# A recommender tower with other orders on ScalarE, GpSimd and SyncE, and one subtraction per chunk moved to VectorE

## The diff under test

- ScalarE, first half: in each chunk `relu12` of the chunk before now comes behind `take_near`, then `pairs_hi` ahead of `hidden_hi`, and `take_chunk` behind the first layer's relu; before, `relu12` of the chunk itself, which waits for VectorE's last addition of that chunk, and `take_chunk` stood at the end.
- `rest_out` goes from GpSimd's list to VectorE's, behind half 9 in the first half of the program, behind half 7 in the second. GpSimd multiplies the pair tiles (`product_out`) ahead of `hidden_lo`.
- VectorE and TensorE: the first layer's matmuls behind half 3 (before half 4, no longer before half 5), its addition behind half 6, not 8, its transposition behind half 8, not 10; the transposition of the second layer's output behind half 3, not 1.
- SyncE: the store of x0 comes ahead of the store of the second layer's output. Six staging slots for weights, not four. The loads of `w2` come ahead of the first pair loads of the third layer.
- Between the layers ScalarE and GpSimd have their splitting of `w2` cut in other places (those parts of the diff are left out here).

```diff
@@ -37,7 +37,7 @@
 TOP_IN = 3 * O + 16
 M1, M2 = 512, 256
 KT1 = -(-TOP_IN // P)
-NSLOT = 4
+NSLOT = 6
 
 
 def group_cols(g):
@@ -126,7 +126,12 @@
 
         def slot(layer, s):
             k = s % NSLOT
-            first = k * n_slot if k < 2 else (at_far if layer else at_x0 + D * XE) + (k - 2) * n_slot
+            if k < 2:
+                first = k * n_slot
+            elif layer:
+                first = at_gath + (k - 2) * n_slot
+            else:
+                first = at_x0 + D * XE + (k - 2) * n_slot if k < 4 else at_out + (k - 4) * n_slot
             return area[:, first:first + n_slot]
 
         def stage(layer, g):
...
@@ -377,6 +383,7 @@
                 elif layer:
                     wait_split(sp, 0, NG - 1)
                     sp.wait_ge(p0_lo_done, NCH)
+                    sp.wait_ge(x0_row, 2 * NCH)
                 arrived = raw_in[(layer * NSEQ + s) % NSLOT]
                 sp.dma_start(to[:, 0, :], w[0:GA, cols]).then_inc(arrived, 16)
                 for j in range(3):
...
@@ -429,13 +436,15 @@
 
                 sp.wait_ge(z0t_stored[u], uses(i, u, 64))
                 wait(sp, po_lo_done, i - 1)
+                wait(sp, hT_lo, 2 * (i - 1))
                 read_h(i, i, u)
 
             def ahead(c, u):
-                if not isinstance(c, int) or c >= 1:
+                if has(c + 3):
+                    store_x0t(c + 3, 1 - u)
+                if c >= 1:
                     store_z1t(c - 1, 1 - u)
                 if has(c + 3):
-                    store_x0t(c + 3, 1 - u)
                     load_far(c + 3, 1 - u)
                 if has(c + 2):
                     store_z0t(c + 2, u)
@@ -458,6 +467,7 @@
             load_far(1, 1)
             store_x0t(2, 0)
             load_far(2, 0)
+            wait_split(sp, 0, NG - 1)
             store_z0t(0, 0)
             load_h1(0, 0)
             store_z0t(1, 1)
@@ -465,17 +475,21 @@
             for c in range(NCH - 2):
                 ahead(c, c % 2)
 
-            store_z1t(NCH - 3, 1)
-            for u in range(2):
-                sp.wait_ge(z1t_stored[u], 64 * (NCH // 2 - 1))
-                load_h(NCH + u, u)
             for k in range(NOG):
                 load_out(w2, b2, 1, k)
-            for g in range(NG):
+            for g in range(NSLOT - NOG):
                 load_group(w2, 1, g)
-            store_z1t(NCH - 2, 0)
+            sp.wait_ge(z1t_stored[0], 64 * (NCH // 2 - 1))
+            load_h(NCH, 0)
+            store_z1t(NCH - 3, 1)
+            sp.wait_ge(z1t_stored[1], 64 * (NCH // 2 - 1))
+            load_h(NCH + 1, 1)
+            for g in range(NSLOT - NOG, NG):
+                load_group(w2, 1, g)
+                if g == 8:
+                    store_z1t(NCH - 2, 0)
+                    load_h(NCH + 2, 0)
             store_z1t(NCH - 1, 1)
-            load_h(NCH + 2, 0)
             load_h(NCH + 3, 1)
 
             wait_split(sp, 1, NG - 1)
...
@@ -538,17 +553,16 @@
             sum0(1)
             steps = 12
             for c in range(NCH - 1):
+                product_out(pool, nc.gpsimd, c + 1, (c + 1) % 2)
                 hidden_lo(c + 1, (c + 1) % 2)
-                product_out(pool, nc.gpsimd, c + 1, (c + 1) % 2)
-                if c >= 1:
-                    sum12(1, c - 1, c - 1)
                 b, d = c // D + 1, c % D
                 if b < NBLK and d < steps:
                     if d == 0:
                         wait(pool, x0_row, 2 * c)
                     for f in range(F * d // steps, F * (d + 1) // steps):
                         gather(b, f)
-                rest_out(pool, nc.gpsimd, c + 1, (c + 1) % 2)
+                if c >= 1:
+                    sum12(1, c - 1, c - 1)
                 if has(c + 3):
                     product0(pool, nc.gpsimd, c + 3)
                 if has(c + 2):
...
@@ -686,25 +695,26 @@
 
             def step1(c):
                 u = c % 2
-                hidden_hi(c + 1, 1 - u)
                 if has(c + 3):
                     take_near(c + 3, 1 - u)
+                if c >= 1:
+                    relu12(c - 1)
                 pairs_hi(c + 1, 1 - u)
+                hidden_hi(c + 1, 1 - u)
                 if has(c + 2):
                     take_z0(c + 2)
                     relu0(c + 2)
+                if has(c + 4):
+                    take_chunk(c + 4)
                 if has(c + 3):
                     product_hi(c + 3, 1 - u)
                 take_zo(c + 1, 1 - u)
-                relu12(c)
-                if has(c + 4):
-                    take_chunk(c + 4)
 
             def step2(c, u):
+                relu12(NCH + c - 1)
+                pairs_hi(NCH + c + 1, 1 - u)
                 hidden_hi(NCH + c + 1, 1 - u)
-                pairs_hi(NCH + c + 1, 1 - u)
                 take_zo(NCH + c + 1, 1 - u)
-                relu12(NCH + c)
 
             round_weights(0, 0, NSEQ)
             take_chunk(0)
...
@@ -840,12 +851,14 @@
 
             def step1(c, u):
                 def between(q):
-                    if q == 1 and (not isinstance(c, int) or c >= 1):
+                    if q == 3 and (not isinstance(c, int) or c >= 1):
                         turn1(c - 1, 1 - u)
+                    if q == 6 and has(c + 2):
+                        z0_add(c + 2)
                     if q == 8 and has(c + 2):
-                        z0_add(c + 2)
-                    if q == 10 and has(c + 2):
                         turn0(c + 2, u)
+                    if q == 9:
+                        rest_out(dve, nc.vector, c + 1, 1 - u)
                     if q == 12:
                         take_x0(c + 1, 1 - u, c + 1)
                 for pos in range(NU):
@@ -855,13 +868,15 @@
                 n = NCH + c
 
                 def between(q):
+                    if q == 7 and not final:
+                        rest_out(dve, nc.vector, n + 1, 1 - u)
                     if q == 12 and not final:
                         take_x0(n + 1, 1 - u, c + 1)
                 for pos in range(NU):
                     scale_unit(2, n, u, ALONE, pos, between)
 
             def split_due(g):
-                return 17 + 3 * g // 2
+                return 18 + 3 * g // 2
 
             def pair_step(layer, order, n, first, hooks):
                 def between(q):
@@ -904,18 +919,25 @@
             step1(NCH - 3, 1)
 
             def between_closing(q):
-                if q == 1:
+                if q == 3:
                     turn1(NCH - 3, 1)
+                    rest_out(dve, nc.vector, NCH - 1, 1)
+                if q == 16:
+                    rest_out(dve, nc.vector, NCH, 0)
+                if q == 31:
+                    rest_out(dve, nc.vector, NCH + 1, 1)
                 if q == 6:
                     take_x0(NCH - 1, 1, NCH - 1)
-                if q == 24:
+                if q == 26:
                     turn1(NCH - 2, 0)
                     take_x0(NCH, 0, 0)
 
             def between_opening(q):
-                if q == 1:
+                if q == 3:
                     turn1(NCH - 1, 1)
                     take_x0(NCH + 1, 1, 1)
+                if q == 20:
+                    rest_out(dve, nc.vector, NCH + 2, 0)
                 if q == 27:
                     take_x0(NCH + 2, 0, 2)
 
@@ -978,7 +1000,7 @@
                         turn_x0(c + 3, 1 - u)
                     if q == 4 and isinstance(c, int) and c == 0:
                         outer(0)
-                    if q == 5 and has(c + 2):
+                    if q == 4 and has(c + 2):
                         layer0(c + 2)
                     if q == 12:
                         outer(c + 1)
@@ -1028,7 +1050,7 @@
                 u, k = CLOSING[q // 2]
                 if q == 6:
                     outer(NCH - 1)
-                if q == 28:
+                if q == 24:
                     outer(NCH)
                 if k == 0:
                     pe.wait_ge(hT_lo, 2 * (NCH - 2 + u) + 2)
```

More of the change, by code:

```diff
@@ L136, in stage_out @@
             return slot(layer, k).rearrange("p (t o) -> p t o", o=O)
-        assert at_x0 + D * XE + 2 * n_slot <= at_out and at_far + 2 * n_slot <= at_x0
+        assert at_x0 + D * XE + 2 * n_slot <= at_out and at_gath + 4 * n_slot <= at_x0 and 2 * n_slot <= n_out
         at_wt2 = KT1 * M1
@@ L422, in load_h @@
             def load_h(n, u):
-                wait(sp, po_lo_done, n - 1)
+                sp.wait_ge(hT_lo, 2 * (n - 1))
+                sp.wait_ge(po_lo_done, n - 1)
                 read_h(n, n - NCH, u)
@@ L487, in _ @@
                 sp.wait_ge(z1t_stored[u], 64 * (NCH // 2))
-            over_pairs(sp, NCH + 4, 2 * NCH, load_h)
+            for n in range(NCH + 4, 2 * NCH):
+                load_h(n, n % 2)
             sp.wait_ge(top_act, 7)
@@ L566, in split_w2 @@
                         split_lo(nc.gpsimd, 1, s - NOG).then_inc(w_lo_done, 1)
-            split_w2(0, NOG + 3)
+            product_out(pool, nc.gpsimd, NCH, 0)
+            split_w2(0, NOG + 7)
             hidden_lo(NCH, 0)
```

(33 more changed lines are left out.)

## The program it belongs to

```python
x0 = x = h = e                      # e: [512, 39, 16], gathered from 39 tables
for W, b in ((W0, b0), (W1, b1), (W2, b2)):      # W0: [200, 39, 39]; W1, W2: [200, 39, 200]
    z = einsum('bfd,bgd,ofg->bod', x0, h, W) + b[None, :, None]
    h = relu(z)
    xs.append(h)
z = concatenate(xs, axis=1).sum(axis=2)          # [512, 600]
h = concatenate([z, dense_ctx], axis=1)
h = relu(h @ W_top1 + b_top1)                    # 616 -> 512
h = relu(h @ W_top2 + b_top2)                    # 512 -> 256
y = h @ W_top3                                   # 256 -> 1
```

## The kernel as it stood

| what | before |
|---|---|
| PE, DVE, ACT, POOL busy over the span | 91%, 71%, 21%, 53% |
| PE busy, 0 to 120 us | 41.76 of 120 us |
| PE busy, 250 to 600 us | 315.66 of 350 us |
| PE busy, 600 to 1000 us | 360.56 of 400 us |
| PE busy, 1000 to 1400 us | 367.48 of 400 us |
| PE busy, 1400 to 1500 us | 83.61 of 100 us |
| PE busy, 1500 to 1560 us | 41.29 of 60 us |
| PE busy, 1800 to 2100 us | 299.23 of 300 us |
| DVE busy, 1800 to 2100 us | 240.45 of 300 us |
| L319 `rest_out` on POOL, 127 of them, mean | 2975 ns |
| L319 `rest_out` on DVE, the one of chunk 0 | 1494 ns |
| L795 transposition on DVE, mean | 399 ns |

### One profiled run, no edit

One profiled execution on the slowest core, in us unless ns is written; L12 is line 12 of the kernel. 1 busy time (PEld: TensorE's weight loads), 2 busy tenths in 40 slices (PEclk: granted clock), 3 DMA queues, 4 the chain that ended last, 5 costly groups with the idle time before them and its releaser, 6 DMA issues.

```text
span 2667.6 us, 45850 instructions
## 1 busy us (share of the span) xinstructions
PE 2426.0 (91%) x11792; PEld 2083.1 (78%) x11792; DVE 1901.8 (71%) x5521; ACT 549.1 (21%) x1188; POOL 1418.3 (53%) x1015
## 2 busy tenths in 40 slices
PE   0788999889899998999998789999999999999999
PEld 0677777777777777888887578888888888888885
DVE  4566666666676666666766777888777778877784
ACT  4222222222222222222221411111111111111111
POOL 6576665666656666555554634444444444444441
PEclk9999999999999999999999899999999999999999
DMA  6333333333233333333333442112222211222210
GB/s 172 69 69 70 68 70 71 72 70 68 65 76 71 69 69 69 68 71 73 69 70 84 128 88 47 45 41 44 47 47 47 47 43 42 46 47 47 47 36 1
DMA packets 422061, 169.76 MB, mean 64 GB/s; under 512 B 145922, under 2 KB 421392, under 8 KB 422009
## 3 DMA queue, kind: packets, MB, share of 16 engines
q1 hardware_dynamic: 417017, 167.96, 28.0%
q0 software_dynamic: 4992, 1.29, 0.6%
HBM read 149.95 MB, written 19.17 MB: 63 GB/s over the span
## 4 chain that ended last, share of the span: by engine, by line
PE 75%; POOL 10%; issue 6%; DVE 4%; ACT 2%; DMA 1%; SPq 1%; DVEq 0%; ACTq 0%; POOLq 0%
PE y_ps L969 14%; PE y_ps L972 14%; PE y_ps L970 14%; PE y_ps L971 14%; PE zo_ps L956 10%; PE zo_ps L957 4%; POOL area L507 4%; DVE acc L829 3%; POOL area L315 3%; POOL po_lo L319 3%; PE z_ps L945 2%; PE z_ps L946 1%; DVE z_sum L839 1%; PE xa_ps L933 1%; ACT area L629 1%
## 5 line engine op out<-in xcount | busy, mean ns | idle before, releaser
L829 DVE SCALAR_TENSOR_TENSOR acc<-y_ps,x,acc 128x200 f32<-128x200 f32 x4736 | 1651.8, 416 | 633.1 <-PE y_ps L972 611.4
L969 PE MATMUL y_ps<-w_hi,hT 128*128 128x500 f32 (+1 forms) x2048 | 801.6, 391 | 11.2 <-DVE acc L829 7.9
L970 PE MATMUL y_ps<-w_hi,hT 128*128 128x500 f32 (+1 forms) x2048 | 786.5, 384 | 0.0
L972 PE MATMUL y_ps<-w_st,hT 126*128 126x500 f32 (+1 forms) x2048 | 786.3, 384 | 0.0
L971 PE MATMUL y_ps<-w_lo,hT 128*128 128x500 f32 (+1 forms) x2048 | 784.9, 383 | 0.0
L513 POOL TENSOR_TENSOR hT<-h_raw,hT 128x128 fp32r<-128x128 f32 x128 | 59.8, 467 | 911.6 <-ACT hT L672 911.6
L956 PE MATMUL zo_ps<-w_out,po_hi 117*128 117x400 f32 (+1 forms) x1280 | 407.0, 379 | 53.3 <-POOL po_lo L319 50.7
L969 PEld LDWEIGHTS y_ps<-w_hi,hT 128*128 128x128 f32 x2048 | 389.9, 190 | 75.1 <-DVE acc L829 11.9
L971 PEld LDWEIGHTS y_ps<-w_lo,hT 128*128 128x128 f32 x2048 | 385.6, 188 | 70.4
L972 PEld LDWEIGHTS y_ps<-w_st,hT 126*128 126x128 f32 x2048 | 385.6, 188 | 69.6
L970 PEld LDWEIGHTS y_ps<-w_hi,hT 128*128 128x128 f32 x2048 | 390.5, 191 | 57.8
(11 more groups left out here) (89 smaller groups left out, 1574.1 us busy)
## 6 DMA issues: line engine op xcount, KB each, us to landing
area<-z_turned SPq DMA_DIRECT2D x384, 195.0 KB
area<-x_turned SPq DMA_DIRECT2D x64, 409.5 KB
z_turned<-z_turn SPq DMA_DIRECT2D x512, 28.0 KB, 1.6
h_raw<-z_turned SPq DMA_DIRECT2D x128, 64.0 KB
h_raw<-z_turned SPq DMA_DIRECT2D x384, 21.0 KB
area<-w_dram SPq DMA_DIRECT2D x38, 200.0 KB
near_out<-x_turned SPq DMA_DIRECT2D x128, 58.5 KB
area<-w_dram SPq DMA_DIRECT2D x114, 65.6 KB
```

What stands on the lines that cost most here:

```text
L829: nc.vector.scalar_tensor_tensor(out=to, in0=part, scalar=scale, in1=to if f >= 2 else zo_sb[:, u, f * O:(f + 1) * O], op0=ALU.mult, op1=A ...
L969: nc.tensor.matmul(y, hT[:, u, 0, :], w_hi[:, cols], start=True, stop=False)
L970: nc.tensor.matmul(y, hT[:, u, 1, :], w_hi[:, cols], start=False, stop=False)
L972: nc.tensor.matmul(y, hT[0:RS, u, 2, :], w_st[0:RS, cols], start=False, stop=True).then_inc(y_done, 1)
```

## Expected

TensorE was taken to bound the kernel. Winning 1.66 + 0.38 - 1.1 = 0.94 us a chunk gave 57 us over 60 chunks, plus 13 between the layers: 2664 - 57 - 13 = 2594; predicted 2592 us, range 2545 to 2625.

## Timing with the edit

The edit cost 0.99% of the run time.

The changed kernel takes 2691.8 us (median of 4 runs, 2684.13 to 2696.39); the kernel before, timed beside it, 2665.22 us. The ratio is 1.0099, 95% interval 1.0065 to 1.0134: slower by 1%. I had forecast 2592 us.

A forecast was written before the change was run, and what follows sets the result against it.

The forecast's parts named there:

- The wait for the shifted window: First half: TensorE's 86.1 us wait for shifted embeddings, 1.66 us in each of 52 chunks, was to go.
- The other terms: Second half: nothing won, TensorE being busy; between the layers: earlier `w2` loads save some 13 us of 35 idle.
- The new wait of 1.1 us a chunk: First half: `outer` waits about 1.1 us a chunk for VectorE's subtraction, done 3.83 us after half 8.
- the lower bound: Whole kernel: if pair tiles land early and VectorE lags less, the new wait vanishes; time near 2545 us.
- The rival I named: First half: late pair rows delay `pairs_hi` and VectorE, `outer` waits 2.6 us, 2685 us; chance of slower 0.05.

## Afterwards

### Why the prediction was wrong

The main cause of the measured outcome: in the first half of the program `rest_out`, the subtraction that makes the pair tiles' low part, stands on VectorE behind half 9, too late for TensorE, which needs it ahead of half 12. With that one call back on GpSimd and all else of the change kept, the kernel takes 2501.67 us and not 2691.8 (there it stands ahead of the gathers, before the change it stood behind them). So the call costs 190 us and eats a gain of 163 us from the rest. 117 of the 190 us come from its collision with GpSimd: with the product for the first layer held back until the subtraction was done, and the call left where it is, the kernel took 2574.76 us. The other 73 are close to the wait that is left even so, 1.2 us in each of some 60 chunks. (A chunk is 16 half units of matmuls on TensorE; `outer` is the group of 20 matmuls that needs the low part.)

- **The wait for the shifted window goes: right.** It was 86.1 us between 250 and 1400 us and is absent after.
- **The other terms: a little low.** For the second half of the program, where TensorE was busy 299.23 of 300 us, I gave no gain, and it won 10.5 us: a chunk took 17.2 and 17.5 us in turn before and takes 17.15 us after, so a busy share of 99.7% did not mean that nothing could be won. Between the layers I gave 13 us, and it won 20.6.
- **The new wait of 1.1 us a chunk: the step that failed.** I summed VectorE's way from half 8 to the end of the subtraction as 0.40 + 1.05 + 1.49. The order of events was right, the last term was mis-sized. 1.49 us was the duration of the single `rest_out` that VectorE had done before, at the start, when GpSimd was not in its way. In its new place it falls on GpSimd's product for the first layer (2.1 us), and between 250 and 1400 us it takes 2.55 us at the median and up to 3.3. TensorE then waits 2.1 us a chunk. With that product held back until the subtraction was done, the subtraction took 1.48 us, the wait was 1.2 us, nearly as I had counted it, and the kernel took 2574.76 us, 17 us under my forecast of 2592; the two terms above that were a little low come to 18.
- **The price of an idle microsecond: missing.** I took a wait as costing its own length. Before, TensorE's idle time in a chunk came mostly as 1.66 us in one place, and its clock seldom fell: 0.99 was granted on average from 250 to 1400 us, and `outer` took over 3.5 us in 5 of 53 chunks. After, it comes as one wait of 1.1 to 3.0 us, 2.1 on average, and in 32 of 50 chunks the granted clock falls to 0.50 in the 20 matmuls behind it (0.95 on average from 250 to 1400 us). Over all 50 chunks they take 3.97 us on average and not 3.11. That is 0.86 us a chunk. The two misses account for the first half: over the 56 chunks from 4 to 60 I had counted on winning 53 us, and 48 were lost, 101 us apart; the longer wait is 58 us (56 x 1.04) and the slower `outer` 48 (56 x 0.86), together 5 more than the whole. Six matmuls that nobody needs, put into the wait, gave 68 us back and kept the clock up, at 1.00 from 250 to 1300 us and not 0.95: `outer` took 3.10 us.
- **A slip in the lower bound.** I put the time without any new wait near 2545 us. By the same terms, 2664 less 60 x 2.04 and less 13, it is 2529. With the subtraction on GpSimd, where no new wait arose, the kernel took 2501.67 us.
- **The rival I named** had `outer` waiting 2.6 us because the pair rows landed late. The forecast of 2685 us that went with it is near the measured 2691.8 by luck: the wait is 2.1 us and not 2.6, the slower `outer`, which that sum did not have, made up for it, and the reason was another, for rounding was over well before. In the changed kernel the high part is ready 5.6 to 9.2 us ahead of the subtraction's start in chunks 3 to 60. GpSimd's longer waits for those rows cost nothing; it had become idle enough to be early.

The traces show the collision from both sides. In the changed kernel the subtraction that began 0.52 us into a 2.09 us product took 2.92 us, and the GpSimd addition that took 0.62 us before took 1.86; where the subtraction began first, it took 1.47 us and the product 3.43. VectorE's multiply-adds, which read PSUM and one SBUF tensor, did not collide: in the kernel before, between 250 and 1400 us, those onto `acc` took 415 ns at the median where GpSimd's arithmetic ran all the while (1007 of them) and 417 where none of it ran (760), and GpSimd's 53 subtractions took 2921 to 2994 ns among them. The warning stood in the trace of before as well, at the start, where VectorE makes two low parts for the first layer, of one shape (117x896): the one at 67.75 us, with no GpSimd arithmetic beside it, took 1.09 us, and the one at 75.22 us, 0.29 us into GpSimd's product (74.93 to 77.00), took 2.73. So it was to be read there that moving this one subtraction to VectorE turns work that did not collide where it stood into work that can.

What stays open: how much each of the other orders won; and when a long wait brings the clock down: of the 46 waits of 1.6 us or more in chunks 3 to 60, 10 had no slow `outer` behind them, one of 2.67 us among these. Between the profiled executions without and with the six matmuls, 57 us apart, `outer` accounts for 49, and the rest was not traced.

### What to carry to other kernels

When a call moves to another engine, price it beside what the other engines do at that moment (here GpSimd, at work on SBUF), not by a lone instance from a quiet stretch: 2.55 us at the median, not 1.49. Read how long the data had been ready at the new place: here 5.6 us or more, which said that the call could stand two halves earlier, worth 133 us. And price TensorE's idle time by the length of the single wait: two short waits and one long wait of the same sum were not the same, since the clock fell mostly behind the long one (not always: 36 of 46).

### What was not expected of the hardware

- A 117x1280 subtraction on VectorE takes 1.48 us alone and up to 3.3 us in the first half's steady stretch when GpSimd works on SBUF beside it. It is no even sharing: in the chunk shown (1067 us) it ended about 1.35 us after the product it had met, which took 2.09 us, no longer than the 2.12 us it takes at the median where it was held back until the subtraction was done.
- In the changed kernel, among chunks 3 to 60, `outer` took 3.02 us in all 12 chunks where the wait ahead of it was under 1.6 us, and over 4 us in 36 of the 46 others. In the chunk shown the clock fell, from 1.00 to 0.50, some 1.3 us after work had been taken up again.
- Useless work made the kernel faster: 6 added matmuls of 500 columns in each chunk, 2691.8 to 2623.6 us.
- The same collision struck a second instruction, the addition that closes a chunk, which also has both inputs in SBUF. GpSimd's product of the pair tiles, now at the head of its chunk, falls on it: 366 to 368 ns before, over 400 ns in 35 of 51 chunks after (first line before, second after, 250 to 1400 us). It cost little, for VectorE had made up the time by half 9 in most chunks (46 of the 52 from 6 to 57).

```profile
L839 DVE TENSOR_TENSOR z_sum<-acc x52: 366/366/368, 273.0 to 1383.7; 128x200 f32<-128x200 f32 x52
```

```profile
L850 DVE TENSOR_TENSOR z_sum<-acc x51: 366/1389/3116, 250.4 to 1390.5; 128x200 f32<-128x200 f32 x51
```
